# A two-layer graph convolution: fewer hand-offs between engines in its head, between its layers and at its end

## The chip, the cores and the metric

The kernel runs on one core of one Trainium2 chip. Five engines work side by side, each with its own instruction queue: TensorE (PE in the profile, with its weight loads as PEld), VectorE (DVE), ScalarE (ACT), GpSimd (POOL) and SyncE (SP, which here only issues DMAs). They meet at semaphores. The metric is the device time of one execution in microseconds (us), as the median of several runs.

## The reference

There are 3125 nodes with 64 features and 100,000 edges, sorted by destination. A layer weights each edge's source row by nine basis values, multiplies by nine matrices, sums by destination and adds a root term and a bias; two layers with relu follow each other, then the input is added and each row is normalised.

```python
def _quad_basis(v):
    return jnp.stack([0.5 * v * v - v + 0.5, -v * v + v + 0.5, 0.5 * v * v], axis=-1)

def spline_conv(x, src, dst, pseudo, W, root, bias, n_nodes):
    b0, b1 = _quad_basis(pseudo[:, 0]), _quad_basis(pseudo[:, 1])
    B = (b0[:, :, None] * b1[:, None, :]).reshape(pseudo.shape[0], 9)
    x_src = x[src]
    msg = sum(B[:, k:k + 1] * (x_src @ W[k]) for k in range(9))
    return jax.ops.segment_sum(msg, dst, num_segments=n_nodes) + x @ root + bias

h = jax.nn.relu(spline_conv(x, src, dst, pseudo, W1, root1, b1, 3125))
h = jax.nn.relu(spline_conv(h, src, dst, pseudo, W2, root2, b2, 3125))
return layernorm(x + h)        # per row, eps 1e-5, no scale
```

## The kernel before

**The order of the sums.** The kernel sums first and multiplies by the weights last. `acc` holds, for each node, nine planes of 64 sums (one for each basis value) and the input itself as a tenth: 128 partitions by 5 planes (`KH`) by 3200 nodes (`NPAD`). The lower 64 partitions hold basis values 0 to 4, the upper ones 5 to 8 and, in plane `KH - 1`, the layer's input, transposed. When all edges are in, ten products with `wst` (the "dense" stage) give the layer's output.

**Bodies.** The edges are cut into 784 tiles of 128. A body is 14 tiles, in two halves of 7 (`g` = 0, 1), and a layer is 56 bodies, written as a loop over groups of four (`QUADS` = 14, `Q` = 4). The source rows of a body reach `xg` in two ways:
- 9 or 10 of the 14 tiles are *gathered*: GpSimd issues one indirect DMA for each tile (`gather_body`, L342). `xg` has two buffers, so the gathers of body b wait until TensorE has multiplied body b - 2 (`s_mm`).
- the other 5 or 4 are *picked*: VectorE writes 25 comparison blocks into the one buffer `pick` (`pick_block`, L712), in five fifths of five blocks; TensorE multiplies them by the node table `parts` (three bf16 parts of each row, `pick_fifth`, L587); ScalarE copies the first part to `xg` (`keep_picked`, L446), VectorE adds the other two (`add_middle` L811, `add_low` L817, after which `s_picked` rises).

VectorE also makes for each body the one-hot windows of destinations (`make_hot`, L724) and their products with the basis values (`make_rhs`, L731, one for each half). TensorE multiplies `xg` by them (`multiply`, L605), VectorE adds each tile's result to its window in `acc` (`add_tile`, L838). TensorE's order in a body is: three fifths of the next body's picks, the multiplications of this body, the other two fifths. VectorE's order is: 14 additions with a pick block of the second next body after each, the products for the next body, the rest of the picks.

**The head.** SyncE loads the source list, the destination list, the edge attributes, `x` and the weights, and stores the source numbers as fp16 (`src16_dram`), from which `src_b` is loaded for the picks. VectorE converts and works out window bases (L679 to L692). TensorE transposes these tables and `x` in 17 batches of up to four tiles (`BATCHES`), which ScalarE evacuates (`evacuate`, L388 to L400); for the attributes it makes three squares of each value (`quad`). ScalarE clears the upper half of four planes (L481), GpSimd the lower half of all (L321). After that come the first picks, the first basis values (L307) and the first multiplications. The rest of the basis values is made later: VectorE makes two thirds between the first body's additions and its products (`finish_basis`), GpSimd one third, between the gathers of bodies 0 and 1.

**Between the layers.** VectorE sets a mark once all additions and the last products are done (L936, `s_acc`); TensorE waits for it, multiplies pairs of node chunks by the weights (L649), and turns each chunk back into rows (`turn_back`, L534) after ScalarE's relu (L508). ScalarE copies the rows to `h_rows` (`keep_rows`, L428), from which SyncE stores them; ScalarE and VectorE split them into the three parts (L460, L697, L464, L701). GpSimd clears the lower half of `acc` (L330), VectorE the upper half between the chunks (`clear`, L794). GpSimd's first gather of layer 2 waits for all stores of `h` (`s_hd`).

**The end.** The same dense stage; then per chunk VectorE adds `x`, takes the mean, subtracts it (L964 to L970), ScalarE squares (L434), VectorE sums (L954), ScalarE takes the root (L439), VectorE inverts (L959), GpSimd scales (L377), SyncE stores.

## Time and profile before

| | |
|---|---|
| median of 3 runs | 1462.6 us (1461.61 to 1464.01) |
| the profiled execution | 1462.09 us |
| its span in the trace | 1460.3 us |
| granted TensorE clock, mean over the span | 0.981 |
| busy: PE, DVE, POOL, ACT | 94%, 81%, 73%, 13% |

The span is what the trace covers; the execution's time has 1.8 us around it. PE and PEld overlap. A gather counts as busy on POOL for 0.95 to 1.06 us, and some 0.30 us lie between two even when they are issued back to back, so that POOL is full at 76%. "issue" in a view is time for which the profile names nothing that the engine waited for.

### The profile page before, as it was taken

The page shows a single profiled execution, that of the slowest core. Times are in us where ns is not written, and L with a number is a line of the kernel's source. Part 1 is how long each engine was busy: PE and PEld are TensorE (multiplying, and loading weights), DVE is VectorE, ACT ScalarE, POOL GpSimd, SP SyncE. Part 2 cuts the span into 40 slices and gives each one's busy share as a digit, 9 for nine tenths or more (in the row PEclk, how much of TensorE's full clock was granted, in tenths as well). Part 3 has the DMA queues.
Part 4 walks back from the last instruction along what each step waited for, and adds up shares of the span by engine and source line. Part 5 has one row for each costly group of instructions (what it writes and reads, how often), then busy time and mean ns, then how long its engine had stood idle before and what let it go on. Part 6 is the DMA issues. An engine that isn't in the chain of part 4 may idle for free.

```text
span 1460.3 us, 53101 instructions
## 1 busy us (share of the span) xinstructions
PE 1372.6 (94%) x19848; PEld 1318.2 (90%) x19848; DVE 1178.7 (81%) x5042; ACT 189.5 (13%) x420; POOL 1061.0 (73%) x1063
## 2 busy tenths in 40 slices
PE   3799999999999999999789999999999999999975
PEld 2799999999999999999669999999999999999972
DVE  7988878887797879888667878888898888888863
ACT  5310111011101111010030111011110111011102
POOL 8667777777777777777367777777777777777751
PEclk9999999999999999999889999999999999999987
DMA  4111111111111111112012111111111111111110
GB/s 105 25 37 39 39 39 38 38 40 39 38 38 39 39 39 38 42 37 42 15 43 43 40 39 39 38 40 39 39 40 42 40 39 39 38 40 39 34 24 22
DMA packets 59734, 57.04 MB, mean 39 GB/s; under 512 B 28612, under 2 KB 42612, under 8 KB 59483
## 3 DMA queue, kind: packets, MB, share of 16 engines
q0 software_dynamic: 33152, 34.01, 13.5%
q1 hardware_dynamic: 26428, 21.56, 4.9%
q14 instruction: 130, 1.06, 0.2%
q8 instruction: 24, 0.39, 0.1%
HBM read 53.70 MB, written 1.80 MB: 38 GB/s over the span
## 4 chain that ended last, share of the span: by engine, by line
PE 60%; DVE 15%; issue 11%; POOL 7%; DVEq 3%; DMA 2%; ACT 1%; POOLq 0%; SPq 0%
PE bank L587 49%; PE bank L605 10%; DVE stage L712 7%; POOL xg L342 7%; DVE acc L838 3%; PE bank L649 2%; DVEq L827 2%; DVE rhs L731 2%; DMA xg<-h_dram,idx 2%; DVE stage L679 1%; DVE basis L307 1%; DVE bank L724 0%; DVEq L838 0%; DVE xg L811 0%; DMA stage<-in_src_dram 0%
## 5 line engine op out<-in xcount | busy, mean ns | idle before, releaser
L587 PE MATMUL bank<-parts,stage 125*128 125x192 bf16 x13300 | 1126.5, 247 | 25.1 <-DVE stage L712 18.5
L587 PEld LDWEIGHTS bank<-parts,stage 125*128 125x128 bf16 x13300 | 1094.1, 98 | 37.1 <-DVE stage L712 25.0
L712 DVE TENSOR_SCALAR stage<-src_p 125x640 bf16<-125x640 f16 (+1 forms) x2800 | 822.3, 320 | 8.6 <-PE bank L587 6.2
L342 POOL DMA_INDIRECT xg<-in_x_dram,idx x518 | 515.2, 995 | 173.4 <-issue 163.1
L342 POOL DMA_INDIRECT xg<-h_dram,idx x518 | 506.8, 978 | 165.2 <-issue 160.7
L838 DVE TENSOR_TENSOR acc<-acc,bank 128x40 f32 x1568 | 294.9, 188 | 211.7 <-issue 105.3
L605 PEld LDWEIGHTS bank<-rhs,xg 128*64 128x64 f32 x6272 | 194.9, 139 | 31.8 <-issue 25.4
L605 PE MATMUL bank<-rhs,xg 128*64 128x40 f32 (+1 forms) x6272 | 207.1, 228 | 13.6 <-DMA xg<-h_dram,idx 9.8
L446 ACT COPY xg<-bank 128x320 f32<-128x320 f32 x112 | 46.2, 413 | 1188.4 <-PE bank L587 1188.4
L731 DVE TENSOR_TENSOR rhs<-basis,bank 128x504 f32<-128x504 f32 x224 | 142.1, 676 | 14.8 <-DVE bank L724 0.2
L421 ACT ACTIVATE src_p<-src_b,lane 125x640 f16<-125x640 f16 x110 | 88.4, 804 | 2.9 <-issue 2.3
L817 DVE TENSOR_TENSOR xg<-xg,bank 128x320 f32<-128x320 f32 x112 | 51.6, 460 | 0.1
L811 DVE TENSOR_TENSOR xg<-xg,bank 128x320 f32<-128x320 f32 x112 | 51.5, 460 | 0.0
L649 PE MATMUL bank<-acc,wst 128*64 128x500 f32 (+3 forms) x160 | 33.7, 566 | 8.6 <-DVE mark L936 8.6
L649 PEld LDWEIGHTS bank<-acc,wst 128*64 128x64 f32 x160 | 12.5, 153 | 26.4 <-issue 16.6
L724 DVE TENSOR_TENSOR bank<-window_i,relT 128x112 f32<-128x112 int16 x112 | 30.5, 272 | 0.1
L572 PE MATMUL bank<-ident,stage 98*128 98x98 f32 x40 | 7.8, 377 | 22.2 <-DVE stage L679 15.9
L330 POOL MEMSET acc<- 64x2500 f32 (+3 forms) x8 | 13.5, 1721 | 19.3 <-PE bank L649 19.3
L572 PEld LDWEIGHTS bank<-ident,stage 98*128 98x128 f32 x40 | 6.3, 224 | 23.4 <-issue 15.8
L377 POOL TENSOR_TENSOR h_rows<-h_rows,yrstd 125x256 f32<-125x256 f32 (+3 forms) x8 | 4.2, 519 | 30.9 <-DVE yrstd L959 30.7
L403 ACT CAST idx<-srcT 128x9 int32 (+1 forms) x112 | 20.7, 187 | 0.0
L794 DVE MEMSET acc<- 64x2000 f32 (+3 forms) x8 | 10.9, 1360 | 10.3 <-PE bank L649 7.9
(74 smaller groups left out, 158.3 us busy)
## 6 DMA issues: line engine op xcount, KB each, us to landing
src_b<-src_dram SPq DMA_DIRECT2D x84, 156.2 KB
xg<-in_x_dram,idx POOLq DMA_INDIRECT x518
xg<-h_dram,idx POOLq DMA_INDIRECT x518
src_b<-src_dram SPq DMA_DIRECT2D x28, 125.0 KB
x_rows<-in_x_dram SPq DMA_DIRECT2D x1, 781.2 KB
stage<-in_edge_attr_dram SPq DMA_DIRECT2D x1, 768.0 KB
h_dram<-h_rows SPq DMA_DIRECT2D x4, 125.0 KB
out_dram<-h_rows SPq DMA_DIRECT2D x4, 125.0 KB
```

What stands on the lines that cost most here:

```text
L342: pool.indirect_dma_start(xg[:, b % 2, t, :], None, table, bass.IndirectOffsetOnAxis(idx[:, b, t:t + 1], 0),).then_inc(s_gather[b], 16)
L421: nc.scalar.activation(src_p[:, to, 0:n], src_b[:, to, 0:n], ACT.Identity, bias=lane[:]).then_inc(s_lane, 1)
L446: nc.scalar.copy(xg[:, b % 2, GATHERS[b % Q]:BT], ps_p[b % 2][:, 0:PICKS[b % Q], 0:C]).then_inc(s_kept, 1)
L587: last = nc.tensor.matmul(ps_p[b % 2][:, r, 0:3 * C], pick[:, j, r * E:(r + 1) * E], parts[:, j].rearrange("p n c -> p (n c)"),  start=(j ...
L605: last = nc.tensor.matmul(ps_e[g][cols, u * KH * W:u * KH * W + n], xg[:, b % 2, t, :], rhs[:, t, ks, :], start=True, stop=True)
L649: last = nc.tensor.matmul(ps_d[p][half, 0:m * P], wst[l][:, k, :], acc[:, k, c * P:(c + m) * P], start=(k == 0), stop=(k == KH - 1))
L712: return nc.vector.tensor_scalar(pick[:, j, 0:n], src_p[:, b % 2, 0:n], float(P * j - MID), None, ALU.is_equal)
L724: nc.vector.tensor_tensor(hot[:], window.broadcast_to([E, BT, W]), rel.broadcast_to([E, BT, W]), ALU.is_equal).then_inc(s_hot, 1)
L731: nc.vector.tensor_tensor(rhs[:, mine], bs.rearrange("p u (k o) -> p u k o", o=1).broadcast_to([E, n, K, W]), hot[:, mine].rearrange("p u ...
L811: nc.vector.tensor_tensor(rows, rows, ps_p[b % 2][:, 0:PICKS[b % Q], C:2 * C], ALU.add).then_inc(s_mid, 1)
L817: nc.vector.tensor_tensor(rows, rows, ps_p[b % 2][:, 0:PICKS[b % Q], 2 * C:3 * C], ALU.add).then_inc(s_picked, 1)
L838: nc.vector.tensor_tensor(window, window, part, ALU.add).then_inc(s_add, 1)
```

## The change

**Head.** The loads go out in the order source, destination, `x`, attributes; the weights' loads come after those of the window bases. The 17 batches of transposes become 9 of up to eight tiles, in two banks each, in the order source, `x` (4), far, relative destinations, attributes (2). Planes are cleared by three engines: GpSimd plane 0 and a quarter plane, VectorE plane 1, ScalarE planes 2 and 3 at the start and a quarter plane after its last evacuation. VectorE makes the basis values of the first four bodies before the first multiplication and all others in four pieces after bodies 0 to 3; GpSimd makes none. The first body is multiplied ahead of all picks of the second.

**Loop.** The gathers of the two halves have semaphores of their own, and `multiply` waits for the picked rows only ahead of the second half, and for both products ahead of the first.

**Between the layers.** The dense stage waits for the last addition (`s_add`), not for a mark. GpSimd alone clears, pair by pair. VectorE copies the rows, TensorE begins the picks of layer 2 as parts get ready. VectorE also subtracts each row's mean from `x_rows` there.

**End.** `turn_back` of layer 2 multiplies by a centring matrix in place of the identity, so rows come out with their mean already gone; the scaling moves from GpSimd to VectorE, and a first root is taken ahead of the chunks.

```diff
@@ loads (SP)
-            for one in lists[0:2]:
-                load_list(*one, 0, PADS, RG * E)
-            for i, one in enumerate(lists):
-                if i == 2:
-                    load_list(*one, 0, PADS, RG * E)
-                sp.wait_ge(s_pads, i + 1)
-                load_list(*one, PADS, FULL, RG * E)
-                load_list(*one, FULL, ROWS, TAIL)
+            load_list(*lists[0], 0, PADS, RG * E)
+            load_tails(0)
+            load_list(*lists[1], 0, PADS, RG * E)
+            load_tails(1)
             sp.dma_start(x_rows[:], node_view(x)).then_inc(s_x, 16)
-            for l, (Wl, root, b) in enumerate(LAYERS):
...
+            load_list(*lists[2], 0, PADS, RG * E)
+            load_tails(2)
             sp.wait_ge(s_rows, SRC_16)
@@ clears, gathers (POOL)
-            nc.gpsimd.memset(acc[0:C], 0.0).then_inc(s_zero, 1)
+            nc.gpsimd.memset(acc[:, 0, :], 0.0).then_inc(s_zero, 1)
+            nc.gpsimd.memset(acc[0:C, KH - 1, 0:NPAD // 2], 0.0).then_inc(s_zero, 1)
...
-                    for n, (c, m) in enumerate(CHUNKS):
-                        pool.wait_ge(s_dense, n // 2 + 1)
-                        nc.gpsimd.memset(acc[0:C, :, c * P:(c + m) * P], 0.0).then_inc(s_clear, 1)
+                    for p, ((c, m), (c2, m2)) in enumerate(DENSE_PAIRS):
+                        nodes = slice(c * P, (c2 + m2) * P)
+                        pool.wait_ge(s_dense, p + 1)
+                        nc.gpsimd.memset(acc[:, 0:KH - 1, nodes], 0.0)
+                        nc.gpsimd.memset(acc[0:C, KH - 1, nodes], 0.0).then_inc(s_clear, 1)
...
-                                                    ).then_inc(s_gather[b], 16)
+                                                    ).then_inc(s_gather[b][g], 16)
-                    make_basis(nc.gpsimd, 2, BT, T).then_inc(s_shared, 1)
@@ ScalarE's head
+            act.wait_ge(s_bias, 1)
+            clear(acc[:, 2:KH - 1])
+            evacuate(0)
...
+            split_high(x_rows[:], 0, NB)
+            for n in range(1, XS):
                 evacuate(n)
             split_middle(h_rows[:], 0, NB, 0)
-            for n in range(V, NBATCH):
+            for n in range(XS, NBATCH):
                 evacuate(n)
-            nc.scalar.copy(acc[C:2 * C, 0:KH - 1], zero[C:2 * C, :].rearrange("c (k n) -> c k n", k=1).broadcast_to(
-                [C, KH - 1, NPAD])).then_inc(s_zero_up, 1)
+            clear(acc[0:C, KH - 1:KH, NPAD // 2:NPAD])
@@ turn_back, multiply and the dense wait (PE)
+                    last = nc.tensor.matmul(rows, nodes, centre[C:2 * C, :], start=True, stop=True)
...
-                    pe.wait_ge(s_gather[b], i * (16 * GATHERS[b]) + 16 * GATHERS[b] * (l * QUADS + 1))
-                    pe.wait_ge(s_picked, body + 2)
                     for g in range(G):
-                        pe.wait_ge(s_rhs[g], body + 1)
+                        each = 16 * DMA_TILES[b][g]
+                        pe.wait_ge(s_gather[b][g], i * each + each * (l * QUADS + 1))
+                        if g == G - 1:
+                            pe.wait_ge(s_picked, body + 2)
+                        pe.wait_ge(s_rhs[G - 1], body + 1)
...
-                pe.wait_ge(s_acc, l + 1)
+                pe.wait_ge(s_add, (l + 1) * T + 1)
@@ VectorE: head, basis, between the layers, end
-            nc.vector.memset(basis[:, :, K:2 * KH], 0.0)
+            nc.vector.memset(acc[C:2 * C, KH - 1, NODES:NPAD], 0.0).then_inc(s_zero, 1)
+            nc.vector.memset(acc[:, 1, :], 0.0).then_inc(s_zero, 1)
...
             for i in range(3):
-                last = make_basis(nc.vector, i, 0, BT)
+                last = make_basis(nc.vector, i, 0, Q * BT)
...
+            def add_basis(piece):
+                each = -(-(T - Q * BT) // Q)
+                first = Q * BT + piece * each
+                end = min(T, first + each)
+                for i in range(3):
+                    last = make_basis(nc.vector, i, first, end)
...
+                dve.wait_ge(s_ht, n + 1)
+                nc.vector.tensor_copy(h_rows[:, c:c + m, :], ps_t[n % 4][0:P, 0:m * C].rearrange(
+                    "p (j c) -> p j c", c=C)).then_inc(s_hr, 1)
...
+            def centre_x():
+                nc.vector.tensor_scalar(centre[C:2 * C, :], ident[C:2 * C, C:2 * C], -1.0 / C, None, ALU.add)
+                link(nc.vector.tensor_reduce(ysum[:], x_rows[:], AX, ALU.add))
+                link(nc.vector.tensor_scalar(ysum[:], ysum[:], -1.0 / C, None, ALU.mult))
+                mean = ysum[:].rearrange("p (j o) -> p j o", o=1).broadcast_to([P, NB, C])
+                nc.vector.tensor_tensor(x_rows[:], x_rows[:], mean, ALU.add).then_inc(s_centre, 1)
...
+                link(nc.vector.reciprocal(yrstd[:, c:c + m], ystd[:, c:c + m]))
+                scale = yrstd[:, c:c + m].rearrange("p (j o) -> p j o", o=1).broadcast_to([P, m, C])
+                nc.vector.tensor_tensor(y, y, scale, ALU.mult).then_inc(s_fin, 1)
...
-                link(nc.vector.tensor_reduce(ysum[:, c:c + m], y, AX, ALU.add))
-                link(nc.vector.tensor_scalar(ysum[:, c:c + m], ysum[:, c:c + m], -1.0 / C, None, ALU.mult))
-                mean = ysum[:, c:c + m].rearrange("p (j o) -> p j o", o=1).broadcast_to([P, m, C])
-                nc.vector.tensor_tensor(y, y, mean, ALU.add).then_inc(s_cent, 1)
```

## Rows read from the trace of the kernel before

**Rows 1.** Busy time of PE, PEld, DVE, ACT, POOL with counts, clock, DMA, by stretch.
```profile
137.00:721.00 584.00, 568.39 (x8475) 554.27 (x8472) 483.97 (x2162) 59.98 (x147) 436.55 (x445) 1.00 0.19 38
```
**Rows 2.** Timeline: first, one and last of layer 2's 518 gathers (start, duration).
```profile
751.44 0.95 POOL L342 DMA_INDIRECT xg<-h_dram,idx  x1 [7.68 <-issue]
...
1137.94 1.06 POOL L342 DMA_INDIRECT xg<-h_dram,idx  x1 [0.30 <-issue]
...
1414.83 0.94 POOL L342 DMA_INDIRECT xg<-h_dram,idx  x1 [0.30 <-issue]
```
**Rows 3.** Waits by engine from 137 to 721: total us, times, longest.
```profile
DVE acc L838 <- issue: 56.6, 17, 5.5
```
**Rows 4.** Timeline of the head, all engines, in order of time.
```profile
1.74 13.42 POOL L321 MEMSET acc<- 64x16000 f32 x1
...
4.18 12.90 SPq L253 DMA_DIRECT2D wst<-in_L_gnn_W_dram  x1
6.81 8.90 DVE L679 CAST stage<-stage 98x1024 f32<-98x1024 int32 x1 [2.88 <-DMA stage<-in_src_dram]
...
16.28 0.67 DVE L682 CAST stage<-stage 98x1024 f32<-98x1024 int32 x1
...
21.45 1.21 DVE L692 TENSOR_REDUCE far_col<-stage 98x1 f32<-98x1024 f32 x1
...
27.37 0.99 ACT L396 ACTIVATE stage<-bank,plus_root 128x392 f32<-128x392 f32 x1
28.07 1.01 ACT L397 ACTIVATE stage<-bank,minus_half 128x392 f32<-128x392 f32 x1
...
37.02 10.86 ACT L481 COPY acc<-zero 64x12800 f32<-64x12800 f32 x1
```
**Rows 5.** DMA from 14 to 16 us: packets, bytes, rate.
```profile
DMA packets 705, 0.18 MB, mean 90 GB/s; under 512 B 705, under 2 KB 705, under 8 KB 705
```
**Rows 6.** Timeline of the first bodies.
```profile
46.20 6.26 DVE L712 TENSOR_SCALAR stage<-src_p 125x640 bf16<-125x640 f16 x25
...
55.15 1.82 PE L605 MATMUL bank<-rhs,xg 128*64 128x40 f32 x56
56.31 0.20 DVE L838 TENSOR_TENSOR acc<-acc,bank 128x40 f32 x1 [2.93 <-PE bank L605]
...
61.38 8.39 DVE L307 TENSOR_TENSOR basis<-stage 128x2310 f32<-128x2310 f32 x2
...
62.24 4.13 POOL L342 DMA_INDIRECT xg<-in_x_dram,idx  x1 [0.30 <-issue]
...
88.77 0.20 DVE L838 TENSOR_TENSOR acc<-acc,bank 128x40 f32 x1 [1.18 <-PE bank L605]
...
100.12 0.20 DVE L838 TENSOR_TENSOR acc<-acc,bank 128x40 f32 x1 [1.16 <-PE bank L605]
...
162.12 0.20 DVE L838 TENSOR_TENSOR acc<-acc,bank 128x40 f32 x1 [5.02 <-issue]
```
**Rows 7.** Timeline between the layers.
```profile
721.54 1.27 DVE L731 TENSOR_TENSOR rhs<-basis,bank 128x504 f32<-128x504 f32 x2
...
730.29 13.47 POOL L330 MEMSET acc<- 64x2500 f32 x8 [19.31 <-PE bank L649]
...
737.49 1.73 DVE L794 MEMSET acc<- 64x2000 f32 x1 [0.47 <-ACT parts L460]
...
748.55 0.21 ACT L428 COPY h_rows<-bank 125x64 f32<-125x64 f32 x1
```
**Rows 8.** Timeline of the end.
```profile
1417.33 3.21 PE L605 MATMUL bank<-rhs,xg 128*64 128x40 f32 x56 [6.11 <-DMA xg<-h_dram,idx]
1419.19 2.16 DVE L838 TENSOR_TENSOR acc<-acc,bank 128x40 f32 x7 [5.25 <-PE bank L605]
...
1424.11 10.77 PE L649 MATMUL bank<-acc,wst 128*64 128x500 f32 x40 [3.57 <-DVE mark L936]
...
1443.88 0.35 DVE L967 TENSOR_REDUCE ysum<-h_rows 125x3 f32<-125x192 f32 x1
```

More of the change, by code:

```diff
@@ L54, in spline_gnn_program @@
     CB = 4
-    XCHUNKS = [(c, min(CB, NB - c)) for c in range(0, NB, CB)]
+    XCHUNKS = [(c, min(2 * CB, NB - c)) for c in range(0, NB, 2 * CB)]
     DENSE_PAIRS = [((0, 4), (4, 4)), ((8, 4), (12, 4)), ((16, 3), (19, 3)), ((22, 2), (24, 1))]
@@ L182, in spline_gnn_program @@
         s_idx = [sem(f"s_idx{i}") for i in range(Q)]
-        s_gather = [sem(f"s_gather{b}") for b in range(Q)]
+        s_gather = [[sem(f"s_gather{b}_{g}") for g in range(G)] for b in range(Q)]
         s_src16 = sem("s_src16")
@@ L617, in run_body @@
                     if pick_next:
-                        for q in range(AHEAD, FIFTHS):
+                        for q in range(before, FIFTHS):
                             pick_fifth(body + 1, b + 1, q)
                 for q in range(FIFTHS):
+                    ready = sum(c < (q + 1) * NQ for c, m in CHUNKS) if l else 0
+                    pe.wait_ge(s_parts, 1 + ready)
                     pick_fifth(l * BODIES, 0, q)
+                if l == 1:
+                    pe.wait_ge(s_hi, len(CHUNKS) + 1)
+                    pe.wait_ge(s_hr, len(CHUNKS))
                 pe.wait_ge(s_blank, l + 1)
@@ L625, in _ @@
                     pe.wait_ge(s_flag, 1)
-                with pe.Fori(0, QUADS - 1) as i:
+                    pe.wait_ge(s_ev, NBATCH)
+                    for b in range(Q):
+                        run_body(0, b, rows_first=(b == 0))
+                with pe.Fori(1 if l == 0 else 0, QUADS - 1) as i:
                     for b in range(Q):
@@ L853, in products @@
                     if g == 0:
-                        if first:
-                            finish_basis()
                         dve.wait_ge(s_rhs[G - 1], body + 1)
@@ L886, in run_body @@
                         pick_for_second(j)
+                if piece is not None:
+                    add_basis(piece)
             for l in range(2):
```

297 lines of the change are left out of this document (141 added, 156 removed).

## Prediction

> **What bounds the kernel now.** I read the table of busy time by stretch first: in layer 1's loop TensorE works 568.4 of 584 us [rows 1]. That looks like the bound, but GpSimd's timeline says more. In layer 2 its 518 gathers run from 751.44 to 1414.83 with never more than 0.31 us between two [rows 2]: (1414.83 - 751.44) / 517 = 1.283 us each, 47.5 us for the 37 of a group of four bodies. Layer 2 is thus as long as its gathers, and it moves only with the first of them. In layer 1 a group takes 47.7 us, and the waits show VectorE at fault: it resumes some 5 us late at each turn of the loop (56.6 us in 17 waits) and TensorE waits for its pick blocks [rows 3]. Nothing in the change shortens either loop. What counts is when three points come: the loop's steady state in layer 1, layer 2's first gather, and the end after the last gather.
>
> **Head.** The source list's cast takes 8.90 us, the same cast of the destination list 0.67 us [rows 4]; it ends at 15.71, half a microsecond after GpSimd's 13.42-us clear. GpSimd's share is now 3200 + 1600 elements at 13.42 / 16000 us, 4.0 us, done by 5.8. VectorE's own plane costs as much as the same size on GpSimd, 2.7 us, and fits ahead of the list's landing at 6.8. So the cast ends at 7.5, 8.2 us earlier. The Trainium skill says the same of the pair (SBUF — State Buffer, Who interferes with whom: a two-port VectorE operation and GpSimd shut each other out for a whole instruction); the measured 8.90 against 0.67 agrees.
>
> That is not all kept, since the attributes now wait behind `x`. The 3125 rows of `x` move at 705 per 2 us [rows 5], 8.9 us, and end when SyncE's held issue does, 17.1 [rows 4]; so lists and attributes filled about 2 to 8.2 us, and half of those bytes are attributes (two numbers for each edge against two lists of one), 3 us. `x` lands near 14.2, the attributes near 17.1.
>
> ScalarE sets the rest: clear 6400 / 12800 of 10.86 us, 5.4, until 8.0, hidden by the cast and the transposes; source tables and indices until 10.9; first part of `x` (1.5) from 14.3; the `x` copies, paced by the transposes of `x` (5.1), until 19.8; second part (1.5), far and relative (2.8), until 24.2; the squares until 32.6: twelve halves, printed at 0.99 and 1.01 but started 0.70 apart (27.37, 28.07) [rows 4], 8.4 as six whole ones. Meanwhile VectorE writes the first pick blocks until 30.3 and TensorE uses them until 34.9. After 32.6 VectorE has blanks 0.3, negation 1.0, three small basis products 0.9, window 0.3, products 1.3: 36.6. The first multiplication starts at 36.7 against 55.15 [rows 6].
>
> From there VectorE sets the pace: additions of picked rows 1.0, 25 blocks of the second body 6.26 [rows 6], first addition at 44.0 against 56.31. A body costs it 100.12 - 88.77 - 1.16 = 10.2 us of work [rows 6]. Basis work is 12 products of 546 elements. From below 546 at one per 1.2 ns (as 1024 elements in 1.21 us, [rows 4]) is 0.65, from above 8.39 / 2 / 2310 x 546 is 0.99 [rows 6]: 7.8 to 12, and 1.5 for the blanks. I take 12, as the row is the same operation. Body 8's first addition: 44.0 + 8 x 10.2 + 13.5 + 4.6 (loop turn, 56.6 us over 12.2 groups, [rows 3]) = 143.7 against 162.12 [rows 6], 18.4 earlier; TensorE's own work, 10.4 + 1.8 for a body, nearly touches that, so I keep **17.5**. If ScalarE's squares cost 0.99 each without overlap and `x` lands 3 later, 11; if basis is at its low price, 20.
>
> The weights' ten loads, now behind the base loads on SyncE's queue, hold up the third body's `src_b` by some 10 us; it comes by 30 and is wanted after 45. Without that cover picks would wait. GpSimd has cover too: body 2's gathers start at 37.6, and body 8's are done before 137, needed at 140. One gather took 4.13 us under VectorE's 4.19-us basis product [rows 6]; pieces of 1 us hold gathers up as long, 12 us in all at most, some of it while GpSimd waits anyway. With no cover that would take 3 from the 17.5.
>
> **End of layer 1.** VectorE finishes its 14 additions at 721.3, then products for the next body and the mark let TensorE start at 722.88. Waiting on the additions leaves 721.4: **1.5** [rows 7].
>
> **Between the layers.** Clears of 1.73 us stand between VectorE's chunks [rows 7], and the last rows are copied at 748.55, 2.9 us before the first gather [rows 2]. Without them and with VectorE copying, I follow each chunk, by the sizes of such operations (some 0.4 us for each of copy, high part, rest and low part), with the last pair's relu at about 743.1; the last copy ends at 747.0 if dense started as before, **1.8** earlier. GpSimd clears as many elements as before (13.47 us from 730.29, [rows 7]) and ends by 744, covered by the copies. Subtracting means (1600-element operations, some 4 us) lies under TensorE's first pair, 7 us. TensorE's early picks are worth nothing: gathers set layer 2. Range of this part 0 to 3. No row has a VectorE copy out of PSUM beside GpSimd's clears. Its bound from above is a copy that waits them all out, as the cast did; that is a rival below. From below it is 0.4, the copy on ScalarE. I take the latter, because the sums of rows with PSUM (L838) keep 0.20 us beside gathers [rows 6]. The Trainium skill points the same way (VectorE: DVE Perf Modes, Mode 2×_2P: two ports only for SBUF operands); by it the forecast stays, and without it the rival would weigh more.
>
> **Last body.** The picked rows and 10 gathers were waited for at once: 56 products from 1417.33, first addition at 1419.19, dense at 1424.11 [rows 8]. Now 7 tiles are ready some 3 us earlier and VectorE adds them; after the landing come 28 products (half of 3.21), their latency (0.2) and 7 additions (2.16): 1421.4, **2.7** earlier. In the loop the split brings nothing. It adds a wait between the halves; at some 0.05 us on 56 bodies of layer 1, where TensorE has little slack, I book **+1**.
>
> **Final stage.** From dense to the last scaling are now 1450.9 - 1424.1 = 26.8 us. Per chunk VectorE loses mean sum (0.35), its factor and the subtraction (0.35) [rows 8] and takes over the scaling (0.35). Followed chunk by chunk with the table load already done, VectorE is still the last, at +25.0: **1.8**. Below 0 if its queue with two waits on ScalarE per chunk stalls; above 4 if it doesn't.
>
> Sum: -17.5 - 1.5 - 1.8 - 2.7 - 1.8 + 1 = -24.3. The profiled execution's 1462.09 becomes 1437.8; the median of the runs lies 0.5 above that execution, so 1438.
>
> **Rivals.**
> (A) *Copies shut out.* VectorE's row copies wait until GpSimd's last clear at 743.8; then eight chunks follow one another at 1.65 us, last copy 755.6, against 747.0 forecast, and 1.4 for what then queues behind: 10 lost, 1448. For it: the 8.90-us cast. Against: those operands were all in SBUF.
> (B) *The cast was slow for another cause*, such as the loads under way until 17.1; the change does not free it. Then source tables come 8.2 later; ScalarE catches up part while `x` lands: first multiplication 40.3, 3.6 lost, 1441.5. For it: one row only. Against: it ends with the clear.
> (C) *Slower: GpSimd pushed off its pace.* Gathers last 0.94 to 1.06, 1.25 to 1.36 with the gap [rows 2], depending on what VectorE does beside them. First halves multiplied at other moments shift VectorE against them in layer 2. If all took 1.36, 518 x 0.077 = 40 us more, 1478. It decides from 24.3 / 518 = 47 ns, a mean of 1.33. Against: VectorE's operations in a body are the same.
> (D) *Head saves little.* Attributes behind `x` and twelve longer squares leave 8 of the 17.5, since TensorE or GpSimd then sets the bodies: 1447.
>
> **Numbers.** 0.2% of 1462.6 is 2.9 us, about what a measurement tells from none. Forecast 0.68 (its own range 1432 to 1444), A 0.08, B 0.06, D 0.11, C 0.04 with 0.03 of it slower, and 0.03 for more gain than 30 us. Faster 0.95, within 0.2% 0.02, slower 0.03. The range of 1430 to 1448 leaves out C, the largest gains and part of A and D.
>
> **What would show it.** Right: the source cast at 0.7 us, the first multiplication near 37, the first addition near 44 and body 8's near 144; layer 2's first gather some 20 us earlier, at about 731.6, and its 518 gathers 663 to 665 us long; 7 additions ahead of the last landing; dense 4.3 after the last landing, last scaling 25 after dense. Wrong: a gap among layer 2's gathers, a copy over 1 us between the layers, a TensorE gap between halves, a squares stage past 36, or a wait for `x` on ScalarE past 18.

## Result and the profile after

The changed kernel takes 1446.98 us (median of 4 runs, 1444.52 to 1448.31), the kernel before 1462.32 us beside it: a ratio of 0.9899, 95% interval 0.9885 to 0.9913. It is faster by 15.3 us, where the forecast was 1438 and 24.3. The profiled execution took 1446.45 us, its span is 1444.6 us against 1460.3, so the ledger below is for 15.7 us.

Share of the span by engine on the chain that ended last, from the page of the changed kernel:
```profile
PE 52%; POOL 21%; issue 13%; DVE 7%; DMA 3%; DVEq 1%; SPq 1%; POOLq 0%; ACT 0%
```
and from the page of the kernel before:
```profile
PE 60%; DVE 15%; issue 11%; POOL 7%; DVEq 3%; DMA 2%; ACT 1%; POOLq 0%; SPq 0%
```
VectorE's share of the chain fell from 15% to 7%, and GpSimd's rose from 7% to 21%. The windows view of 137 to 721 us (as [rows 1]) and VectorE's wait there (as [rows 3]):
```profile
137.00:721.00 584.00, 574.60 (x8490) 557.13 (x8489) 490.05 (x2166) 60.39 (x148) 435.65 (x446) 0.99 0.19 38
```
```profile
DVE acc L851 <- issue: 45.8, 14, 4.8
```
VectorE still loses time at the turn of the loop, but less of it. The gathers of layer 1 now run back to back to their end, so layer 1 has become as long as its gathers, as layer 2 was.

Timeline of the head, changed kernel (as [rows 4]; start, duration):
```profile
1.73 2.76 POOL L321 MEMSET acc<- 128x3200 f32 x1
...
3.15 11.10 SPq L235 DMA_DIRECT2D stage<-in_edge_attr_dram  x3
...
6.07 0.63 DVE L684 CAST stage<-stage 98x1024 f32<-98x1024 int32 x1
...
14.30 0.33 SPq L253 DMA_DIRECT2D src_dram<-src  x1
...
16.42 1.53 ACT L451 CAST parts<-x_rows 125x1600 bf16<-125x1600 f32 x1 [5.90 <-DMA x_rows<-in_x_dram]
...
24.82 0.39 DVE L712 TENSOR_SCALAR src_p<-src_b,lane 125x640 f16<-125x640 f16 x1 [4.94 <-DMA src_b<-src_dram]
...
28.42 12.66 PE L577 MATMUL bank<-parts,stage 125*128 125x192 bf16 x125 [3.77 <-DVE parts L706]
...
33.22 1.71 ACT L384 ACTIVATE stage<-bank,minus_half 128x784 f32<-128x784 f32 x1
...
41.01 1.01 PE L597 MATMUL bank<-rhs,xg 128*64 128x40 f32 x28
```
The cast of the source list takes 0.63 us against 8.90, as forecast. But the store of the source numbers, which the picks need, is queued behind the attributes' loads: their issue holds SyncE until 14.25, the source numbers are back at 24.82, and TensorE's picks end at 41.08. `x` is also late: ScalarE gets it at 16.42, where the forecast had about 14.3.

Timeline of the first bodies (as [rows 6]):
```profile
48.69 0.18 DVE L851 TENSOR_TENSOR acc<-acc,bank 128x40 f32 x1
...
58.63 3.11 DVE L307 TENSOR_TENSOR basis<-stage 128x546 f32<-128x546 f32 x3
60.42 1.82 PE L597 MATMUL bank<-rhs,xg 128*64 128x40 f32 x56
...
64.08 0.20 DVE L851 TENSOR_TENSOR acc<-acc,bank 128x40 f32 x1 [2.35 <-issue]
...
108.62 0.72 DVE L789 MEMSET basis<- 128x798 f32 x1 [0.82 <-DVE basis L307]
...
112.69 0.20 DVE L851 TENSOR_TENSOR acc<-acc,bank 128x40 f32 x1 [2.78 <-issue]
...
114.63 8.02 PE L577 MATMUL bank<-parts,stage 125*128 125x192 bf16 x75 [4.77 <-DVE stage L717]
...
122.57 1.82 PE L597 MATMUL bank<-rhs,xg 128*64 128x40 f32 x56
...
124.41 1.04 POOL L342 DMA_INDIRECT xg<-in_x_dram,idx  x1 [6.29 <-PE bank L597]
```
The basis piece ends at 61.74 and TensorE has multiplied since 60.42 (in body 5 the first addition follows 1.3 us behind, 122.57 to 123.84), yet the next addition starts at 64.08. The chain of waits has in that gap:
```profile
61.77 1.03 DVEq L840
62.84 1.03 DVEq L840
```
The end of layer 1 and the stretch between the layers (as [rows 7]):
```profile
706.50 0.95 POOL L342 DMA_INDIRECT xg<-in_x_dram,idx  x1 [0.30 <-issue]
...
708.98 1.72 PE L597 MATMUL bank<-rhs,xg 128*64 128x40 f32 x28 [2.18 <-DMA xg<-in_x_dram,idx]
710.85 2.16 DVE L851 TENSOR_TENSOR acc<-acc,bank 128x40 f32 x7 [0.95 <-PE bank L597]
...
713.06 11.56 PE L653 MATMUL bank<-acc,wst 128*64 128x500 f32 x40 [2.36 <-DVE acc L851]
...
724.74 3.43 POOL L329 MEMSET acc<- 128x4000 f32 x1
725.23 0.42 DVE L801 COPY h_rows<-bank 125x256 f32<-125x256 f32 x1 [6.59 <-PE bank L529]
...
737.16 0.22 DVE L801 COPY h_rows<-bank 125x64 f32<-125x64 f32 x1
...
739.89 3.60 DVE L717 TENSOR_SCALAR stage<-src_p 125x640 bf16<-125x640 f16 x15
740.02 4.29 POOL L342 DMA_INDIRECT xg<-h_dram,idx  x1 [6.04 <-issue]
...
744.62 1.00 POOL L342 DMA_INDIRECT xg<-h_dram,idx  x1 [0.30 <-issue]
```
VectorE's copy out of PSUM takes 0.42 us in the middle of a clear of GpSimd. The first gather of layer 2 comes 11.4 us earlier than in [rows 2], but takes 4.29 us, beside pick blocks of VectorE.

The end (as [rows 8]), and what SyncE waited for at the exit:
```profile
1407.66 0.94 POOL L342 DMA_INDIRECT xg<-h_dram,idx  x1 [0.31 <-issue]
1408.19 2.16 DVE L851 TENSOR_TENSOR acc<-acc,bank 128x40 f32 x7 [2.44 <-PE bank L597]
1410.18 1.71 PE L597 MATMUL bank<-rhs,xg 128*64 128x40 f32 x28 [2.14 <-DMA xg<-h_dram,idx]
1412.05 2.16 DVE L851 TENSOR_TENSOR acc<-acc,bank 128x40 f32 x7 [1.69 <-PE bank L597]
...
1439.97 0.22 DVE L980 TENSOR_TENSOR h_rows<-h_rows,yrstd 125x64 f32<-125x64 f32 x1
```
```profile
SPq L64 <- DMA out_dram<-h_rows: 2.2, 1, 2.2
SPq L64 <- PEq L64: 0.2, 1, 0.2
```
and in the kernel before:
```profile
SPq L64 <- PEq L64: 6.2, 1, 6.2
...
SPq L64 <- DMA out_dram<-h_rows: 2.5, 1, 2.5
```
Before, the exit waited 6.2 us for TensorE's queue, though TensorE's last product had ended at 1443.25, 7.6 us before the last scaling did. That wait is gone, which no step of the forecast had.

**The ledger**, by these points in both traces (dense starts at 722.88 and 1424.11 before, at 713.06 and 1414.26 after):

| stretch | before | after | difference | forecast |
|---|---|---|---|---|
| start to body 5's multiplication | 123.31 | 122.57 | -0.7 | -17.5 |
| from there to layer 1's last gather | 586.7 | 583.9 | -2.8 | +1 |
| to dense | 12.9 | 6.6 | -6.3 | -1.5 |
| dense to layer 2's first gather | 28.6 | 27.0 | -1.6 | -1.8 |
| first to last gather of layer 2 | 663.4 | 667.6 | +4.2 | 0 |
| last gather to dense | 9.3 | 6.6 | -2.7 | -2.7 |
| dense to the last scaling's end | 26.8 | 25.9 | -0.9 | -1.8 |
| from there to the span's end | 9.4 | 4.4 | -5.0 | 0 |
| sum | 1460.3 | 1444.6 | -15.7 | -24.3 |

The rows are rounded. The forecast's -17.5 was made for the first addition of body 8, not for body 5; at that point the lead is 1.9 us (160.18 against 162.12).

### The profile page after: what moved, and what is told of

Same layout as the page of the kernel before. It is cut to its first block, busy times and chain, and to the rows that moved or that the text cites. A ratio compares the mean times of both kernels' runs of the same rounds, so it can differ in the third digit from the quotient of the medians.

```text
span 1444.6 us, 53348 instructions
## 1 busy us (share of the span) xinstructions
PE 1376.4 (95%) x19873; PEld 1323.5 (92%) x19873; DVE 1162.3 (80%) x5040; ACT 183.3 (13%) x402; POOL 1041.5 (72%) x1054
## 4 chain that ended last, share of the span: by engine, by line
PE 52%; POOL 21%; issue 13%; DVE 7%; DMA 3%; DVEq 1%; SPq 1%; POOLq 0%; ACT 0%
PE bank L577 42%; POOL xg L342 21%; PE bank L597 8%; DVE stage L717 3%; PE bank L653 2%; DMA xg<-h_dram,idx 2%; DVE acc L851 1%; DVEq L840 1%; DVE basis L307 1%; SPq L235 1%; DVE rhs L736 1%; DMA src_dram<-src 0%; PE bank L531 0%; DMA src_b<-src_dram 0%; DVE xg L824 0%
## 5 line engine op out<-in xcount | busy, mean ns | idle before, releaser
L577 PE MATMUL bank<-parts,stage 125*128 125x192 bf16 x13300 | 1126.9, 247 | 17.5 <-DVE stage L717 12.9
L717 DVE TENSOR_SCALAR stage<-src_p 125x640 bf16<-125x640 f16 (+1 forms) x2800 | 813.3, 317 | 3.2 <-issue 2.4
L597 PEld LDWEIGHTS bank<-rhs,xg 128*64 128x64 f32 x6272 | 198.1, 140 | 42.0 <-issue 26.6
L597 PE MATMUL bank<-rhs,xg 128*64 128x40 f32 (+1 forms) x6272 | 212.4, 229 | 22.4 <-DMA xg<-h_dram,idx 15.4
L653 PEld LDWEIGHTS bank<-acc,wst 128*64 128x64 f32 x160 | 12.6, 153 | 22.6 <-issue 16.6
L329 POOL MEMSET acc<- 128x4000 f32 (+2 forms) x4 | 10.8, 2702 | 13.1 <-PE bank L653 13.0
L984 DVE TENSOR_TENSOR h_rows<-bank,x_rows 125x256 f32<-125x256 f32 (+3 forms) x8 | 2.9, 362 | 17.4 <-PE bank L531 17.4
L502 ACT ACTIVATE acc<-bank,bias 64x500 f32<-64x500 f32 (+3 forms) x16 | 9.3, 580 | 43.5 <-PE bank L653 43.3
L307 DVE TENSOR_TENSOR basis<-stage 128x546 f32<-128x546 f32 (+1 forms) x15 | 13.5, 1006 | 0.0
```

Source lines behind the costliest of these rows:

```text
L577: last = nc.tensor.matmul(ps_p[b % 2][:, r, 0:3 * C], pick[:, j, r * E:(r + 1) * E], parts[:, j].rearrange("p n c -> p (n c)"),  start=(j ...
L597: last = nc.tensor.matmul(ps_e[g][cols, u * KH * W:u * KH * W + n], xg[:, b % 2, t, :], rhs[:, t, ks, :], start=True, stop=True)
L653: last = nc.tensor.matmul(ps_d[p][half, 0:m * P], wst[l][:, k, :], acc[:, k, c * P:(c + m) * P], start=(k == 0), stop=(k == KH - 1))
L717: return nc.vector.tensor_scalar(pick[:, j, 0:n], src_p[:, b % 2, 0:n], float(P * j - MID), None, ALU.is_equal)
```

## Experiments

Ten kernels were timed in three batches. The kernel before, timed beside each, had medians of 1462.80, 1461.12 and 1461.10 us. The changed kernel itself was not timed in them. Since the median of the kernel before moved by 1.7 us from one batch to another, a difference of less than some 2 us to the changed kernel's 1446.98 is not shown by these times.

The trace of each kernel is one execution, and the head varies between executions. Four kernels below have the changed kernel's head (e8_late, e4_mark, e6_scale, e10_oldend). In them ScalarE gets `x` at 15.4 to 17.7 us, the first multiplication starts at 38.6 to 42.0, and body 5's at 121.9 to 124.1. What one trace shows must be held against this spread.

### The wait behind a basis piece (e1_defer)

The first three pieces no longer end in a wait; the wait stands behind the next body's additions, ahead of the products that read the basis.
```diff
                     last = make_basis(nc.vector, i, first, end)
+                if end < T:
+                    chain[0] += 1
+                    last.then_inc(s_dve, 1)
+                    return
                 link(last)
-                if end < T:
-                    return
...
                         dve.wait_ge(s_rhs[G - 1], body + 1)
+                        if piece:
+                            dve.wait_ge(s_dve, chain[0])
                         make_hot(tile + BT)
```

> The wait that closes each of the first three basis pieces is moved behind the next body's additions; nothing else changes. Theory: the changed kernel's bodies 0 to 3 cost VectorE 15.1 to 18.2 us from first addition to first addition because its sequencer stands in that wait while the products run and only then loads the window bases into registers (2.35 us of idle engine). With the wait moved these loads overlap with the products, first additions lie about 13 us apart, body 5 is multiplied near 116 instead of 122.6, layer 1's last gather comes 5 to 6 us earlier, and the time is 1441. Rival 1: the register loads cost their 2.35 us wherever they stand, spacing stays at 15.2, time 1447. Rival 2: bodies 0 to 3 get shorter but TensorE or the gathers then set the pace, first additions near 13 but less than 2 us kept, 1445.

Measured: 1442.17 us (1439.85 to 1442.27), 0.9860 (0.9843 to 0.9876), 4.8 less than the changed kernel. Its timeline at the first piece:
```profile
58.52 3.10 DVE L307 TENSOR_TENSOR basis<-stage 128x546 f32<-128x546 f32 x3
60.31 1.83 PE L597 MATMUL bank<-rhs,xg 128*64 128x40 f32 x56
61.48 0.20 DVE L853 TENSOR_TENSOR acc<-acc,bank 128x40 f32 x1
```
The same three operations, and the addition follows without a gap. First additions come at 48.58, 61.48, 74.17 and 86.88, 12.7 to 12.9 apart, against 15.1 to 15.4 in the changed kernel. Body 5 is multiplied at 115.71 instead of 122.57, and layer 1's last gather is issued at 699.97 instead of 706.50. Both leads are well over the spread of the head. The traced execution took 1439.85 and the other three 1442.1 to 1442.3, so the trace shows more than the medians' 4.8. The wait is the cause of the stretched bodies. At the fourth piece, which keeps its waits, the gap of 2.82 us is still there.

### The source store ahead of the attributes (e2_store)

```diff
-            load_list(*lists[2], 0, PADS, RG * E)
-            load_tails(2)
             sp.wait_ge(s_rows, SRC_16)
             sp.dma_start(src16_dram.rearrange(...), src_16[:]).then_inc(s_src16, 16)
+            load_list(*lists[2], 0, PADS, RG * E)
+            load_tails(2)
```

> The store of the fp16 source numbers goes out ahead of the attributes' load, so that it waits in the ring behind x only. Theory: the first picks began at 28.4 instead of 24.5 because that store was issued at 14.3 behind the attributes and landed at 20.7. Now the store lands near 17, the sources for the picks near 21, picks begin near 25.5 (the low part of x, ready after 24 to 26, is next in line) and the first multiplication comes at 38 to 39 instead of 41.0; gain 2 to 3 us, 1444.5. Rival: the attributes come 1 us later, ScalarE's squares end at 36 instead of 34.9 and the products come later than the picks allow; first multiplication at 40 to 41, 1447.

Measured: 1445.96 us (1445.23 to 1446.69), 0.9887 (0.9870 to 0.9903). The medians differ by 1.0 us, which is not resolved. In the trace `src_b` is used at 22.71 instead of 24.82, and layer 1's last gather comes 0.8 us earlier. The first multiplication starts at 39.73 instead of 41.01:
```profile
39.73 1.01 PE L597 MATMUL bank<-rhs,xg 128*64 128x40 f32 x28 [0.43 <-DVE rhs L736]
```
That is inside the spread of the head, so the store's place is worth at most some 1.3 us here, and that is not shown by itself. What the line does show is what comes next: the multiplication is now released by VectorE's products, which wait for ScalarE's squares, and not by the picks. So the theory and the rival are each true in part. `x` is first used at 16.50 here too, although the attributes' load is issued only at 14.02, so that load is not what made `x` late.

### All waits ahead of the first half (e3_nosplit)

```diff
                     for g in range(G):
                         each = 16 * DMA_TILES[b][g]
                         pe.wait_ge(s_gather[b][g], i * each + each * (l * QUADS + 1))
-                        if g == G - 1:
-                            pe.wait_ge(s_picked, body + 2)
-                        pe.wait_ge(s_rhs[G - 1], body + 1)
+                    pe.wait_ge(s_picked, body + 2)
+                    for g in range(G):
+                        pe.wait_ge(s_rhs[g], body + 1)
```

> TensorE waits again for all of a body's gathers and its picked rows ahead of the first half; each half waits for its own product. All else as changed. Theory: the split acts only where TensorE waits for a gather to land, so at the last body of each layer, where 7 additions (2.15 us) move back behind the landing: dense starts 2.1 us later in both layers, time 1451. Rival: the split is also what made layer 1's loop faster (a group of four took TensorE 46.9 us instead of 47.7); then groups take 47.7 again, and VectorE's idle time at the loop's turn goes from 3.9 back to 5.1 us; the gathers stay the bound up to 706 all the same, so the time is between 1451 and 1454.

Measured: 1453.59 us (1452.02 to 1454.55), 0.9934 (0.9918 to 0.9951), 6.6 more. From body 5's multiplication (124.59) to the last gather are 584.5 us, as in the changed kernel (583.9). At the turn of the loop VectorE idles 4.9 us twice and then 3.8 to 4.1 us nine times; in the changed kernel it is 3.7 to 4.3 us nine times and then 4.8 us twice; before the change it was 5.0 to 5.5 us eight times and then 4.5 to 4.6. So the split is not what shortened the turn. Its worth lies in the last body of each layer. In layer 1 the 56 products start only at 712.29, and from the last gather to dense are 9.7 us against 6.6; in layer 2 they are 8.9 against 6.6. Together that is 5.4 us. The head of this trace is 2.0 us later as well, but `x` came 2.0 us later in it (18.38 against 16.42), so this is not shown to be the split. The +1 booked for the added wait is not seen.

### Layer 2's early picks (e8_late)

```diff
-                    ready = sum(c < (q + 1) * NQ for c, m in CHUNKS) if l else 0
+                    ready = len(CHUNKS) if l else 0
```

> TensorE starts the picks of layer 2 only when all parts of h are ready, as before the change; nothing else changes. Theory: the first gather of layer 2 took 4.29 us because VectorE, whose pick buffer was already free, wrote 25 blocks one after another just then (from about 739 to 745). With picks that start at about 738.5, blocks come in runs of five, 0.8 us apart, the first gather takes 1.0 to 2.0 us, layer 2's last gather comes 2 to 3 us earlier and the time is 1444.5. Rival: the long first gather has another cause (first use of the h table, a code fetch at 740.0); it stays at 4.3 us, the early picks are worth nothing either way, 1447.

Measured: 1446.49 us (1446.04 to 1446.75), 0.9888 (0.9872 to 0.9905). The first gathers of layer 2 in its timeline:
```profile
741.14 0.95 POOL L342 DMA_INDIRECT xg<-h_dram,idx  x1 [6.08 <-issue]
742.40 0.95 POOL L342 DMA_INDIRECT xg<-h_dram,idx  x1 [0.31 <-issue]
```
The 4.29-us gather is gone, so it was the early pick blocks that held it. The time hardly moves, because layer 1 of this execution ends later: dense starts at 714.72, against 713.06, with the same code up to there. Counted from dense, layer 2's last gather is issued after 692.4 us, against 694.6 in the changed kernel and 693.5 to 694.9 in the other variants. That is the 2 to 3 us expected, less than the 3.3 of the long gather because the others take 1.288 us on average against 1.285. The cause of the long gather is shown, and in the trace its price of some 2 us; the four times don't resolve it.

### GpSimd clears the whole lower half again (e5_clear)

```diff
-            nc.gpsimd.memset(acc[:, 0, :], 0.0).then_inc(s_zero, 1)
-            nc.gpsimd.memset(acc[0:C, KH - 1, 0:NPAD // 2], 0.0).then_inc(s_zero, 1)
+            nc.gpsimd.memset(acc[0:C], 0.0).then_inc(s_zero, 1)
+            nc.gpsimd.memset(acc[C:2 * C, 0, :], 0.0).then_inc(s_zero, 1)
```
VectorE and ScalarE clear the upper half of their planes alone, and ScalarE's last clear is gone.

> GpSimd again clears the lower half of all planes in one 16,000-element operation (13.4 us) and then the upper half of plane 0; VectorE and ScalarE clear the upper halves of planes 1 to 3, in the same times as before this edit. All else as changed. Theory (the shared ports): the source list's cast, ready at 6.1, ends only when that clear does, at 15.2 to 15.8 instead of 6.7; the first gather comes near 20, the store of the source numbers 1.5 us later, the chain of VectorE's splits 4 us later, first multiplication near 45 instead of 41.0, time 1450 to 1451. Rival: the 8.9-us cast came from the loads still under way; then it takes 0.6 us here too, first multiplication at 41, 1447.

Measured: 1449.94 us (1449.47 to 1450.21), 0.9924 (0.9907 to 0.9940), 3.0 more. The interval just touches that of the changed kernel (0.9885 to 0.9913); the four times lie all above its four. Its timeline:
```profile
1.74 13.42 POOL L321 MEMSET acc<- 64x16000 f32 x1
3.32 2.73 DVE L681 MEMSET acc<- 64x3200 f32 x1 [0.61 <-issue]
6.08 9.64 DVE L683 CAST stage<-stage 98x1024 f32<-98x1024 int32 x1
15.22 3.20 POOL L322 MEMSET acc<- 64x3200 f32 x1
15.64 3.33 DVE L684 TENSOR_SCALAR src<-stage 98x1024 f16<-98x1024 int32 x1
...
44.11 1.01 PE L596 MATMUL bank<-rhs,xg 128*64 128x40 f32 x28 [0.37 <-DVE rhs L735]
```
The cast, 0.63 us in the changed kernel, lasts 9.64 and ends half a microsecond behind GpSimd's clear; the next operation, 0.68 there, ends the same way behind the second one. VectorE's own clear beside the first is not held: 2.73 us, as without it. The loads were under way in both kernels, so they are not the cause, and rival B is false. The Trainium skill describes the shared port pair as an exclusive lock that one instruction keeps to its end, and says that a VectorE operation with at most one SBUF input outside the two-port modes does not take it (SBUF — State Buffer, Who interferes with whom); these rows agree, the clear of 2.73 us with the second half of it.

Of the 9 us that the cast loses, the time shows 3.0: the first multiplication moves only from 41.01 to 44.11. There is slack on both ways to it. In the changed kernel the source numbers were held by the attributes until 14.30 anyway; here they are ready at 18.97, 4.7 later. And the products, which release the multiplication here, end 5.2 us later (43.97 against 38.76), but had been ready 2.3 us before their use.

### The mark back (e4_mark)

```diff
-                pe.wait_ge(s_add, (l + 1) * T + 1)
+                pe.wait_ge(s_acc, l + 1)
...
+                nc.vector.memset(mark[:], 0.0).then_inc(s_acc, 1)
                 if l == 0:
```

> The changed kernel, in which the dense stage waits again for a mark that VectorE sets behind the last products, in place of the last addition. By the prediction's step each layer's dense stage starts later by what the mark costs: in layer 1 two products of 0.63 us and the mark, 1.5 us, in layer 2 the mark alone, 0.2 to 1 us (before, dense started 3.57 us after the last products, 1.2 more than now): 1448.5 to 1449.5. Rival: the released time was hidden anyway, since the gathers of layer 2 wait for the stores of h and these for a chain on VectorE that starts behind the same products: 1447.0 to 1447.5.

Measured: 1446.27 us (1445.73 to 1447.30), 0.9897 (0.9880 to 0.9913): no difference that these runs can tell. In the trace the step has its size: from the second half's products to dense are 5.61 us (708.50 to 714.11) against 4.08 (708.98 to 713.06), 1.5 as forecast, and 0.3 in layer 2; the span is 0.9 longer, as layer 1's last gather came 0.5 earlier in this execution, within the spread of the head. I hold the 1.5 us for real and too small for four runs.

### The exit wait (e6_scale, e10_oldend, e7_peel)

Three kernels looked for the edit that took away the 6.2 us. e6_scale is the changed kernel with the scaling back on GpSimd:
```diff
-                link(nc.vector.reciprocal(yrstd[:, c:c + m], ystd[:, c:c + m]))
...
-                nc.vector.tensor_tensor(y, y, scale, ALU.mult).then_inc(s_fin, 1)
+                nc.vector.reciprocal(yrstd[:, c:c + m], ystd[:, c:c + m]).then_inc(s_rstd, 1)
...
+                nc.gpsimd.tensor_tensor(y, y, scale, ALU.mult).then_inc(s_fin, 1)
```

> The last scaling of the rows is GpSimd's again; the rest of the end is as changed. What has to be explained: the span ended 9.4 us after the last scaling before the change and 4.4 us after it, and SyncE waited 6.2 us for TensorE's queue once the stores had landed, which no version since does. Theory 1: work on GpSimd at the end delays the exit; here the 6.2-us wait is back and the time is 1451 to 1453. Theory 2: the exit has to do with something else (where the loops and branches lie); then the wait is not back, VectorE's queue is 0.35 us a chunk shorter and GpSimd's last scaling follows 0.5 us behind, so 1446.5 to 1447.5.

Measured: 1447.15 us (1445.08 to 1448.19), 0.9900 (0.9883 to 0.9916), and the exit's wait for TensorE's queue stays at 0.2 us. e10_oldend has the whole end of the kernel before, except that the first root is still taken ahead of the chunks:
```diff
-                if l == 0:
-                    last = nc.tensor.transpose(rows, nodes, ident[C:2 * C, C:2 * C])
-                else:
-                    last = nc.tensor.matmul(rows, nodes, centre[C:2 * C, :], start=True, stop=True)
+                last = nc.tensor.transpose(rows, nodes, ident[C:2 * C, C:2 * C])
...
+                link(nc.vector.tensor_reduce(ysum[:, c:c + m], y, AX, ALU.add))
+                link(nc.vector.tensor_scalar(ysum[:, c:c + m], ysum[:, c:c + m], -1.0 / C, None, ALU.mult))
...
+                nc.vector.tensor_tensor(y, y, mean, ALU.add).then_inc(s_cent, 1)
```

> The changed kernel with the whole end of the kernel before: layer 2's chunks are turned back with the identity, VectorE adds x, sums, scales and subtracts the mean in each chunk, GpSimd scales; subtracting the mean of x between the layers is gone. Theory 1: the new form of the end is what removed the 6.2-us wait for TensorE's queue at the exit. Then that wait is back, the span ends 9.4 us after the last scaling, and the time is 1446.98 + 5.0 + 1.8 (the final stage's own term) = 1453.8, at least 1451. Theory 2: the wait hangs on something else in TensorE's program, such as its loop structure. Then the exit stays at 4.4 us after the last scaling and only the final stage is longer: 1447.9 to 1449.

Measured: 1446.96 us (1446.60 to 1447.75), 0.9902 (0.9885 to 0.9919), and at its exit:
```profile
SPq L64 <- PEq L64: 0.3, 1, 0.3
```
e7_peel is the kernel before with the first four bodies of TensorE's layer-1 loop written out:
```diff
-                with pe.Fori(0, QUADS - 1) as i:
+                    for b in range(Q):
+                        run_body(0, b)
+                with pe.Fori(1 if l == 0 else 0, QUADS - 1) as i:
```

> The kernel before, with one edit: TensorE's first four bodies of layer 1 are written out ahead of its loop, as in the changed kernel, in the same order of work. What has to be explained: a group of four bodies of layer 1 takes TensorE 47.7 us before and 46.9 us in all versions after, with VectorE idle for 5.1 us at the loop's turn before and 3.5 to 4.9 after; VectorE's code fetch there took 0.87 to 0.94 us before, 0.3 us after the start of another engine's fetch, and 0.31 us after the change. Theory 1: the place of TensorE's loop code shifts its own fetch away from VectorE's; then groups take 46.9 us here, layer 1's last multiplication waits for its gathers, and the time is 1456 to 1459. Theory 2: the shift comes from when the engines run against one another and not from this edit; groups stay at 47.7 and the time at 1462.5.

Measured: 1462.93 us (1460.55 to 1463.98, 10 runs), 1.0008 (0.9998 to 1.0018), and at its exit:
```profile
SPq L64 <- PEq L64: 6.3, 1, 6.3
```
So the wait goes without the new end, and the written-out bodies alone don't take it away. e7_peel also keeps the loop turn of 5.1 us and some 47.8 us for a group. The wait is also absent with the split waits undone (e3_nosplit), with the mark back (e4_mark) and with the early picks undone (e8_late). What is left was not tried: TensorE's 9 batches in place of 17, its first body ahead of the second's picks, the first root ahead of the chunks, or several edits together.

e10_oldend says besides what the new end is worth. From dense to the end of the last scaling are 26.6 to 26.8 us in the three traces with the old end (the kernel before, e7_peel, e10_oldend) and 25.1 to 26.5, 25.8 on average, in the eight with the new one, so some 0.9 us; the medians are the same. With the scaling on GpSimd (e6_scale) it is 25.5, so moving the scaling to VectorE has no visible share in it.

### All findings together (best2)

The changed kernel with three larger pieces behind bodies 0 to 2, all with moved waits, the zeros and copies of the basis behind the fourth body's products, and the source store ahead of the attributes.
```diff
-                each = -(-(T - Q * BT) // Q)
+                each = -(-(T - Q * BT) // (Q - 1))
...
+                if piece < Q - 1:
+                    for i in range(3):
+                        last = make_basis(nc.vector, i, first, end)
+                else:
+                    nc.vector.memset(basis[:, :, K:2 * KH], 0.0)
...
+                    last = nc.vector.tensor_copy(relT[:, T:T + BT], relT[:, 0:BT])
+                chain[0] += 1
+                last.then_inc(s_dve, 1)
```

> The changed kernel with the basis made in three pieces after bodies 0 to 2, each wait moved behind the next body's additions, the blanks after the fourth body's products, and the source numbers stored ahead of the attributes' load. Theory: VectorE pays 4.1 us a piece and no exposed register loads; first additions of bodies 0 to 4 lie 14, 14, 14 and 11.5 us apart (65 us from the first of all to body 5's, against 75 in the changed kernel), body 5 is multiplied near 110 to 112 instead of 122.6, layer 1's last gather comes at 696, and the time is 1437 to 1438. Rival: by then TensorE or GpSimd sets the first bodies (its gathers of bodies 3 to 6 wait for multiplications 12 us apart) and less than 2 us come on top of the 4.8 that moving three waits gave: 1440 to 1441.

Measured: 1436.88 us (1436.54 to 1437.19), 0.9833 (0.9817 to 0.9850), 10.1 less than the changed kernel. Its timeline:
```profile
56.63 4.10 DVE L307 TENSOR_TENSOR basis<-stage 128x729 f32<-128x729 f32 x3
...
60.56 0.21 DVE L852 TENSOR_TENSOR acc<-acc,bank 128x40 f32 x1
```
Body 5 is multiplied at 113.80 and layer 1's last gather is issued at 697.95. From the one to the other are 584.2 us, as in all versions of the changed kernel (583.9 to 584.8): what the head gains, the end gets. Its parts beyond e1_defer were not measured one by one.

## Why the prediction was right or wrong

The direction and the range held, but the sum was too large by 9 us, and that the time fell inside the range is in good part luck. By the ledger, the gains that the forecast had came to 7.4 us of the 25.3 forecast, which are the 24.3 and the +1 (head 0.7, end of layer 1 1.5, between the layers 1.6, last body 2.7, final stage 0.9), and layer 2's gathers took 4.2 back. The other 12.6 us came from where the forecast had nothing or the wrong sign: 2.8 in the loop, 4.8 more at the end of layer 1, 5.0 at the exit. Without them the time would have been near 1459, outside the range.

**Head, -17.5: the step that failed.** Its body 8 was to have its first addition at 143.7; it came at 160.18. The 16.5 us divide so:
- 4.7 were lost by the first addition (48.69 against 44.0), because the first multiplication came at 41.01 and not 36.7. Two chains lead to it, and both were late. TensorE's picks ended last, at 41.08: they began at 28.42, behind the low part of `x`, which VectorE makes after its first pick blocks and these after the source numbers. I had let those come early: on SyncE's queue I had followed the weights' loads, but not the source store behind the attributes' held issue. The other chain is ScalarE's: the first part of `x` began at 16.42 and not 14.3, the squares, forecast until 32.6, ended at 34.9, and VectorE's products at 38.76 and not 36.6. With the store moved (e2_store) the picks are no longer last, and the multiplication still comes 3.0 us after the forecast. Why `x` lands late stays open.
- 9.7 were lost over the four pieces (the fourth body's successor starts at 112.69, forecast 98.3). The term of 13.5 us for the basis work and its blanks measured 23.2 (112.69 - 48.69 - 4 x 10.2). The price of the basis operations was right: 3 x 1.006 us measured, 0.99 taken for each. What was missing is the wait that closes a piece: 2.35 us of idle time for each of three, 2.8 and 0.8 for the fourth. e1_defer shows it: the gap goes, and 4.8 us with it.
- 2.1 were lost over the next four bodies, in which TensorE and the gathers set the pace, as far as the waits show.

Rival D had the size (1447) but named the smaller causes: the late squares and the limits of TensorE and GpSimd are in the first and the last of these three items, the waits of the largest are not in it.

**Loop of layer 1, +1: wrong sign.** The stretch became 2.8 us shorter, since a group of four takes 46.9 us on TensorE (157.03 to 673.24 over 11 groups) against 47.7, as long as GpSimd is not waited for. "Nothing in the change shortens either loop" was false. The split is not what did it (e3_nosplit), nor the written-out bodies (e7_peel). One thing goes with it in the traces' packets of the instruction queue. Between 150 and 650 us, at all 11 turns of the kernel before, and of e7_peel, two instruction loads start 0.3 to 0.5 us apart, and the second takes 0.87 to 0.94 us. In the ten kernels with the change no two start less than 2.2 us apart, and none takes over 0.73 us. In the changed kernel VectorE's first addition follows the load at the turn by 4.4 to 4.6 us, where it came 5.5 to 5.7 us after the first of the two. No run moves these loads alone, so whether they are the cause stays open.

**End of layer 1, -1.5: right, and more beside it.** e4_mark has the 1.5 in its trace. The other 4.8 of the 6.3 come with the gathers being the last to arrive: I gave the split's 2.7 us only to layer 2, since before the change VectorE was last in layer 1. Once it isn't, its last body ends like layer 2's, 6.6 us behind the last gather in both. Without the split (e3_nosplit) dense starts 9.7 us behind the last gather of layer 1 (709.05 to 718.71), so the split has 3.1 of the 4.8; the rest, 1.7, is VectorE no longer being behind, which no run shows by itself.

**Between the layers, -1.8: right** (-1.6), and rival A false: all VectorE's copies out of PSUM are 0.22 to 0.42 us beside GpSimd's clears.

**Layer 2's gathers, 0: wrong** by 4.2 us. One gather of 4.29 us takes 3.3, by the early picks that I had priced at nothing (e8_late), and 0.9 is pace: 1.285 us each against 1.283. Rival C's direction, at a tenth of its price.

**Last body, -2.7: right** to the tenth: seven additions ahead of the landing, dense 4.08 us after the second half's products start. The split has 2.3 of it (e3_nosplit) and the missing mark 0.3 (e4_mark), which I had booked for layer 1 only. **Final stage, -1.8:** -0.9 here and some 0.9 over all traces, half of what was taken. **The exit, 0: wrong** by 5.0 us; I had not looked at what the span's last 9.4 us were made of.

## What to carry to other kernels

A wait costs more than the time until its semaphore rises: look at what the engine's sequencer would have done meanwhile, and put the wait in front of the first reader, not behind the writer. Do not take a time inside the forecast range for a confirmed sum: hold each term against its own stretch of the trace. Before you add up gains along a path, ask at each point which engine is last there after the earlier steps, because a step at a place that was covered before (the last body of layer 1) may begin to pay and a lead in the head may not reach the loop. Follow every load that is moved ahead of a store on the same queue down to the store's reader, and read the span to its last microsecond: the exit can hold a wait of its own.

## What the runs showed of the hardware that was not expected

- A wait in VectorE's program keeps its sequencer from reading registers ahead: 2 x 1.03 us on the sequencer, 2.35 us of idle engine, absent when the same wait stands 14 additions later (e1_defer).
- An indirect gather on GpSimd takes 4.29 us in place of 0.95 beside VectorE's fp16 to bf16 comparison blocks, as it took 4.13 beside fp32 products [rows 6]; without these blocks it is 0.95 again (e8_late).
- The exit can wait 6.2 us for TensorE's queue when TensorE's last product is long done (the kernel before; 6.3 in e7_peel), or 0.2 to 0.3 (the changed kernel and all its variants). What decides it stays open.
